# First token group's shared products taken between the expert lists, its second matmuls summed there and held in SBUF

**Profile.** One profiled execution on the slowest core, in us unless ns is written; L12 is line 12 of the kernel. 1 busy time (PEld: TensorE's weight loads), 2 busy tenths in 40 slices (PEclk: granted clock), 3 DMA queues, 4 the chain that ended last, 5 costly groups with the idle time before them and its releaser, 6 DMA issues. The chain is left out here.

```text
span 130.3 us, 2781 instructions
## 1 busy us (share of the span) xinstructions
PE 112.7 (87%) x845; PEld 87.2 (67%) x845; DVE 97.8 (75%) x476; ACT 61.7 (47%) x170; POOL 57.6 (44%) x81
## 2 busy tenths in 40 slices
PE   6999999999999998998885757999999799999400
PEld 2338875786987775786654536787777699999300
DVE  4796598896699989989799876288734189469873
ACT  2186368567279942433441521455364300773651
POOL 2273144665995100000000678758887773006670
PEclk9999999999999999999999995999999999999985
DMA  4990000000079440000000776127311110891044
GB/s 122 361 310 7 0 0 0 5 0 3 0 281 361 159 183 0 0 5 0 5 3 8 219 205 178 42 69 143 52 52 58 53 33 6 283 317 46 0 161 161
DMA packets 9862, 12.66 MB, mean 97 GB/s; under 512 B 1532, under 2 KB 7294, under 8 KB 9842
## 3 DMA queue, kind: packets, MB, share of 16 engines
q1 hardware_dynamic: 6962, 7.02, 16.9%
q0 software_dynamic: 1472, 3.64, 9.9%
q10 hardware_dynamic: 1408, 1.77, 3.8%
HBM read 7.54 MB, written 5.05 MB: 97 GB/s over the span
## 5 line engine op out<-in xcount | busy, mean ns | idle before, releaser
L469 POOL TENSOR_TENSOR rstd<-var,half 128x4 f32<-128x4 f32 x16 | 17.8, 1111 | 27.9 <-DVE var L746 18.7
L517 POOL DMA_INDIRECT xg<-htab,tok x13 | 13.6, 1046 | 33.6 <-DVE tok L1031 30.6
L647 ACT ACTIVATE gu<-bank 128x256 f32<-128x256 f32 x32 | 13.7, 439 | 20.7 <-PE bank L1227 20.7
L1222 PE MATMUL bank<-hT,w1s 128*128 128x256 f32 x64 | 20.6, 404 | 0.0
L1227 PE MATMUL bank<-hT,w3s 128*128 128x256 f32 x64 | 20.2, 398 | 0.0
L1149 PE MATMUL bank<-idle 128*128 128x512 bf16 x53 | 15.1, 440 | 1.3 <-DVE idle L752 1.3
L542 POOL DMA_INDIRECT ytab<-ye,dst x13 | 13.9, 1073 | 4.0 <-issue 3.3
L1263 PE MATMUL bank<-w2m,gu 128*128 128x128 f32 x128 | 14.9, 276 | 0.7 <-issue 0.7
L1263 PEld LDWEIGHTS bank<-w2m,gu 128*128 128x128 f32 x128 | 14.5, 192 | 0.8 <-issue 0.8
L648 ACT ACTIVATE upc<-bank 128x256 f32<-128x256 f32 x32 | 13.7, 439 | 0.0
L1227 PEld LDWEIGHTS bank<-hT,w3s 128*128 128x128 f32 x64 | 11.8, 194 | 1.5
(11 more groups left out here) (173 smaller groups left out, 216.6 us busy)
## 6 DMA issues: line engine op xcount, KB each, us to landing
ytab<-zeros POOLq DMA_DIRECT2D x8, 256.0 KB, 3.8
htab<-h SPq DMA_DIRECT2D x4, 264.0 KB, 2.6
y<-ytab SPq DMA_DIRECT2D x4, 256.0 KB, 5.2
y<-ytab ACTq DMA_DIRECT2D x4, 256.0 KB, 6.0
out<-x_in SPq DMA_DIRECT2D x3, 256.0 KB, 2.1
cst<-in_constants SPq DMA_DIRECT2D x1, 661.5 KB, 6.0
w1e<-in_L_ffn_ew SPq DMA_DIRECT2D x5, 128.0 KB, 2.3
w3e<-in_L_ffn_ew SPq DMA_DIRECT2D x5, 128.0 KB, 2.6
```

The lines of the kernel that those rows point to most:

```text
L469: g_.tensor_tensor(rstd[k][:, q], var[k][:, q], half[:], ALU.pow).then_inc(s_r[k], 1)
L517: g_.indirect_dma_start(out=xg[:, place, :], out_offset=None, in_=htab[:, :], in_offset=bass.IndirectOffsetOnAxis(ap=rows_at, axis=0), bou ...
L647: s_.activation(gu[:, at, half_], bank[UP_BANK[u]][:, 0:256], ACT.Silu)
L1222: t_.matmul(bank[UP_BANK[u]][:, 0:256], w1s[:, k // HB, 128 * (k % HB):128 * (k % HB) + 128], hT[:, at:at + 256], start=True, stop=True)
```

**Old kernel.**

| what | value |
|---|---|
| median of 3 runs | 131.51 us (130.94 to 132.01) |
| profiled execution | 132.19 us, span in the trace 130.3 us |
| busy: PE, DVE, ACT, POOL | 112.7, 97.8, 61.7, 57.6 us |
| shared second matmuls (L1263), PE | 14.9 us, 128 records |
| shared products (L1065), DVE | 9.8 us, 16 of 688 ns |
| copy of 128x256 from PSUM (L648), ACT | 439 ns each |
| gathers (L517) and scatters (L542), POOL | 13 of 1046 ns, 13 of 1073 ns |
| granted TensorE clock, mean | 0.972 |

**Reference program.**

```
x = x + layernorm(attention(layernorm(x)))          # 4 x 512 tokens, D = 128
flat = layernorm(x)                                 # N = 2048 tokens
logits = flat @ gate_w                              # E = 16 experts, top 2 of each token
for each expert in use:                             # at most 320 tokens each
    y = (silu(flat[idx] @ w1) * (flat[idx] @ w3) @ w2) * weight
    out[idx] += y                                   # a scatter-add
shared = mean over 2 shared experts of (silu(flat @ sw1) * (flat @ sw3)) @ sw2
x = x + layernorm(out + shared)
```

**Patch.** The last up moves from the first expert's turn to the lists, and one up's two halves are put around another wait. VectorE takes the four products of group 0 between the token lists, and the second expert's turn takes the next four, so eight are left behind the last expert. TensorE does group 0's second matmuls in four parts of four matmuls, three parts around the fourth expert's prefixes and the last behind the first expert's transposes, all into bank 2. ScalarE copies the sum to SBUF (`held`, over `gu[:, 0, :]`), and TensorE waits for that copy before the first expert's matmuls, which use bank 2. At the end four identity matmuls of `held` stand in place of those sixteen.

```diff
@@ -42,7 +42,7 @@
 AHEAD = 4
 LISTS_AHEAD = 4
 UNROLLED = 8
-IN_SECOND = 4
+IN_LISTS, IN_SECOND = 4, 8
 SCALED = (1, 2)
 BY_SCALAR = 2
 START = 4
@@ -230,6 +230,7 @@
         ye = sb("ye", [128, AHEAD * 3, D])
 
         total = xn[:, :, 0:D]
+        held = gu[:, 0, :]
         res = xs_in
 
         bank = [ctx.enter_context(nc.psum_tensor(f"bank{i}", [128, 512], f32)) for i in range(8)]
@@ -313,6 +314,7 @@
         s_y1 = sem("expert_first_tile_copied")
         s_yl = [sem(f"y{g}_loaded") for g in range(B)]
         s_y3 = sem("choices_added")
+        s_early, s_held = sem("first_group_shared_summed"), sem("first_group_shared_held")
         s_sum = sem("result_summed")
         s_n4, s_fin, s_out = sem("result_normed"), sem("result_ready"), sem("out_written")
         s_v, s_dv = sem("vector_step"), sem("vector_end_step")
@@ -647,7 +649,7 @@
                 s_.activation(gu[:, at, half_], bank[UP_BANK[u]][:, 0:256], ACT.Silu)
                 s_.activation(upc[:, at, half_], bank[UP_BANK[u]][:, 256:512], ACT.Identity).then_inc(s_sil, 1)
 
-            for u in range(HALF_UPS - LATE_UPS):
+            for u in range(HALF_UPS):
                 activate_up(u)
                 if u == BEFORE_SEARCH + 4 * PER_DIGIT - 1:
                     ac.wait_ge(s_kt, 1)
@@ -680,8 +682,8 @@
 
 
             copy_gathered(0, 0)
-            for u in range(HALF_UPS - LATE_UPS, HALF_UPS):
-                activate_up(u)
+            ac.wait_ge(s_early, 1)
+            s_.activation(held, bank[2][:, :], ACT.Identity).then_inc(s_held, 1)
 
             def expert(j, k):
                 hidden(j, k)
@@ -1053,16 +1055,20 @@
             with dv.If(n > 2):
                 compare(2, 0)
             tokens(1, 1)
+
+            def product(at):
+                v.tensor_tensor(gu[:, at, :], gu[:, at, :], upc[:, at, :], ALU.mult).then_inc(s_gu, 1)
+
+            dv.wait_ge(s_sil, 2 * IN_LISTS)
+            product(0), product(1)
             with dv.If(n > 2):
                 with dv.If(n > 3):
                     compare(3, 1)
                 tokens(2, 2)
-                with dv.If(n > 3):
-                    tokens(3, 3)
+            product(2), product(3)
+            with dv.If(n > 3):
+                tokens(3, 3)
             steps = done[0]
-
-            def product(at):
-                v.tensor_tensor(gu[:, at, :], gu[:, at, :], upc[:, at, :], ALU.mult).then_inc(s_gu, 1)
 
             def expert(j, k):
                 if j + LISTS_AHEAD < E:
@@ -1094,7 +1100,7 @@
                     dv.wait_ge(s_es, 2 * j + hb + 1)
                     v.tensor_tensor(gue[:, hb], sile[:, hb], bank[U_BANK[hb]][:, 0:CAP], ALU.mult).then_inc(s_eg, 1)
                 if j == 1:
-                    for at in range(IN_SECOND):
+                    for at in range(IN_LISTS, IN_SECOND):
                         product(at)
                 if j + LISTS_AHEAD < E:
                     with only(dv, n, j + LISTS_AHEAD):
@@ -1326,9 +1332,11 @@
             t_.matmul(bank[6][:, 0:2], cst[:, C_BLOCK:C_BLOCK + 128], tot[:], start=True, stop=True)
             t_.matmul(bank[6][:, 2:4], beforef, tot[:], start=True, stop=True).then_inc(s_eqt, 1)
             up_linear(done_ups + 1), ups(done_ups + 2, done_ups + 3)
+            up_gate(done_ups + 3)
             n = in_use(pe)
             pe.wait_ge(s_R, 1)
             t_.matmul(bank[6][:, 0:CW + 1], deltah[:], R[:], start=True, stop=True).then_inc(s_D, 1)
+            up_linear(done_ups + 3)
             pe.wait_ge(s_Dc, 1)
 
             def prefixes(j, k):
@@ -1342,14 +1350,27 @@
                 last.then_inc(s_G, 1)
 
             prefixes(0, 0)
-            ups(done_ups + 3, done_ups + 4), up_gate(done_ups + 4)
+            up_gate(done_ups + 4)
             prefixes(1, 1)
             up_linear(done_ups + 4), ups(done_ups + 5, done_ups + 6)
             with pe.If(n > 2):
                 prefixes(2, 0)
-            ups(done_ups + 6, HALF_UPS - LATE_UPS)
+            ups(done_ups + 6, HALF_UPS)
+
+            def early_part(k):
+
+                pe.wait_ge(s_gu, k + 1)
+                for t in range(4):
+                    last = t_.matmul(bank[2][:, 128 * t:128 * t + 128], gu[:, k, 128 * t:128 * t + 128], w2m[:, k, :],
+                                     start=t == 0 and k == 0, stop=t == 3 and k == SU - 1)
+                if k == SU - 1:
+                    last.then_inc(s_early, 1)
+
+            pe.wait_ge(s_w2m, 1)
+            early_part(0), early_part(1)
             with pe.If(n > 3):
                 prefixes(3, 1)
+            early_part(2)
 
             def transpose_gathered(j, k):
                 pe.wait_ge(s_gat[k], gathered(j, k))
@@ -1377,10 +1398,11 @@
                                          w2e[:, k, hb, :], start=m == 0 and hb == 0, stop=m == 1 and hb == HB - 1)
                 last.then_inc(s_ed, 1)
 
-            pe.wait_ge(s_sil, HALF_UPS - LATE_UPS)
+            pe.wait_ge(s_sil, HALF_UPS)
 
             transpose_gathered(0, 0)
-            ups(HALF_UPS - LATE_UPS, HALF_UPS)
+            early_part(3)
+            pe.wait_ge(s_held, 1)
 
             def expert(j, k):
                 expert_up(j, k)
@@ -1392,7 +1414,6 @@
 
             repeated(pe, n, expert)
             pe.wait_ge(s_eg, 2 * n + START)
-            pe.wait_ge(s_w2m, 1)
             def down_part(c, k):
                 pe.wait_ge(s_gu, SU * c + k + 1)
                 for t in range(4 * c, 4 * c + 4):
@@ -1401,6 +1422,11 @@
             def downs(c):
                 for k in range(SU):
                     down_part(c, k)
+
+            def early_sum():
+
+                for t in group_tiles(0):
+                    t_.matmul(sum_of(t), ident, held[:, 128 * t:128 * t + 128], start=t == 0, stop=False)
 
             def sums(g):
                 pe.wait_ge(s_y3, g + 1)
@@ -1408,7 +1434,7 @@
                     last = t_.matmul(sum_of(t), ident, y[:, t, :], start=False, stop=t in (3, 7, 11, 13, 15))
                 last.then_inc(s_sum, 1)
 
-            downs(0), downs(1), downs(2)
+            early_sum(), downs(1), downs(2)
             sums(0)
             down_part(3, 0), down_part(3, 1)
             sums(1)
```

**Outcome.** The kernel now needs 1.9% more time.

| | before | after |
|---|---|---|
| median, executions | 131.7 us, 10 (130.94 to 135.9) | 136.07 us, 10 (133.65 to 137.02) |
| profiled execution, its span | 132.19 us, 130.3 us | 135.48 us, 133.7 us |
| mean granted clock of the profiled one | 0.972 | 0.974 |

The ratio after / before is 1.0192, with a 95% interval of 1.0136 to 1.0248; it leaves out the executions that the measurement classes as disturbed, six of the changed kernel's ten, which the median of 136.07 us holds. The lowest times say the same as the ratio: 133.65 against 130.94 us. Mean clocks were 0.985 or 0.986 in the executions of 133.65 to 133.79 us, and 0.953 to 0.965 in all others but the profiled one (0.974).

The account below looks back on a forecast made before the run. The prediction took GpSimd's scatters to bound the first sum as much as TensorE's second matmuls. It summed 131.5 + 0 behind the last expert + 0.4 at the first expert to about 132, predicting 132.2 us, range 130.9 to 133.9.

Parts of the forecast that it names:

- Nothing is gained behind the last expert, as the first sum waits for the scattered rows: Behind the last expert: 2.7 us of TensorE freed, but the first sum still waits for scattered rows; gain about 0.
- The extra work ahead of the first expert makes it 0.7 us later, 0.4 net: Ahead of the first expert: TensorE's added work ends at 82.2 against about 81.5 us; 0.7 later, some 0.3 regained.
- ScalarE's copy with its hand-over: Ahead of the first expert's matmuls: ScalarE's copy into SBUF with its hand-over takes about 0.7 us.
- The other terms: TensorE from 75.11 us: two ups 1.75, four early parts 4 x 0.91, prefixes 0.55, transposes 0.4 us.
- The start before: In the kernel before, the first expert's matmuls, which GpSimd's fifth gather follows, were put at about 81.5 us.
- What lies between the last scatter and the first sum stays as it is: From the last scatter, issued at 107.15 us, to the first sum at 114.38 us: no term for any change.
- TensorE gets back 0.3 us, as its clock does not fall at the lists: At the lists: TensorE stays busy, avoiding the 0.50 clock seen from 78.99 to 81.57 us; gains some 0.3 us.
- The four products fit into VectorE's waits: Between the token lists: VectorE's four moved products, 2.5 us, fit into its waits.
- The clock could fall in the new idle time, to about 133.5 us: Before the first sum: 2.7 us idle halves the clock, about 1.5 us more, 133.5; slower by over 1% given 0.34.

**Why the prediction was wrong.**

The forecast was 132.2 us, in a range of 130.9 to 133.9, with no gain on the path behind the last expert and 0.4 us lost ahead of the experts. The measured median is 136.07 us against 131.7 us, and the ratio 1.0192 (1.0136 to 1.0248). The lowest times are 2.7 us apart, the medians 4.4. All points in the traces are counted from the last list table, which both kernels make before the first expert.

**The main cause is the wait for the held sum ahead of the first expert, which puts off GpSimd's indirect DMAs from the fifth expert's gather on.** The first pair of scattered results is added up 2.13 us later in the changed kernel than before, and from there on both need the same 15.9 us. In the changed kernel TensorE idles 1.32 us at the wait. With that wait moved behind the first half of the first expert, and nothing else changed, GpSimd's first gather for the fifth expert came 1.61 us earlier, and the first pair of scattered results was added up 1.55 us earlier. With TensorE's later idle time filled in both, the wait moved gave 132.18 and 132.19 us in the two executions whose mean clock stayed up (0.981 and 0.982), against 133.35 to 133.76 us on another chip; its other two executions took 133.74 and 133.90 us, and the one of 133.74 us had a fall of the clock at the lists, with its gather late again. With all of the early second matmuls, the copy and the wait taken out the first pair came 3.08 us earlier than in the changed kernel. GpSimd issues its last 16 gathers and scatters with pauses of 0.3 us, so what it loses at the fifth expert is never caught up.

**A second cause comes on top, the clock; that it falls before the sums is shown in one kernel, and argued for the changed one.** The work saved behind the last expert left TensorE idle for 3.13 us. In one trace with about the same idle time (3.21 us, the wait moved) the clock then fell to half for most of the sums: 16 records took 3.19 us against 1.95, and the end came 17.6 us behind the first pair in place of 15.9, so the fall cost 1.7 us. With 14 unused matmuls in the idle time of the changed kernel all four executions took 133.35 to 133.76 us at a mean clock of 0.985 to 0.987, where the changed kernel itself, measured at another time, had 133.65 to 137.02 us and 0.953 to 0.986. Half of its executions lay above 136 us, so if the filling is what made the difference, it is worth about 2.5 us to the median. Not all of that can be the fall before the sums: the changed kernel's traced execution, of 135.48 us, had full clock there and lost its 1.8 us before the last list table, 1.45 of them in 16 records at a clock of 0.50 from 11 us on, long before anything the change touches. No trace shows one of its executions above 136 us. The Trainium skill (TensorE: Matmul & The Clock Gate, "HAM oscillation — how this bites in real kernels") describes the same pattern, a wait for a transfer after which TensorE starts at the low clock. The trace with 3.21 us of idle time agrees; the changed kernel's own trace, with 3.13 us, kept 1.00.

Point by point:

- *Nothing is gained behind the last expert, as the first sum waits for the scattered rows.* Right. The kernel before without those sixteen matmuls at all took 131.95 us beside 132.02 us. TensorE's work and the rows ended together in the trace of before (114.42 and 114.38 us), and did so again with the products moved and no early sums (112.84 and 112.89 us), so taking from TensorE alone could not bring the sum forward.
- *The extra work ahead of the first expert makes it 0.7 us later, 0.4 net.* This step failed, by its size. Counted from the last list table, the first expert's first matmul came 1.44 us later, and the gather for the fifth expert 1.27 us. The term that was mis-sized is ScalarE's copy with its hand-over: 0.7 us in the sum, 1.31 us measured, as 0.68 us passed between the end of the copy (0.61 us) and the first matmul. The other terms, two ups, four early parts, prefixes and transposes, came to 6.34 us in the forecast and took 6.37. The start before was taken as about 81.5 us, where the trace has 81.36. With the wait moved there was no gap, and the matmul followed the early part at once. A likely reading is that TensorE came out of the wait and only then walked into the expert loop, which it otherwise does while its queued matmuls run. The kernel without early sums fits that: there the same matmul waited for another copy by ScalarE, but inside the loop, and started 0.12 us behind its end. The reading was not tried alone.
- *What lies between the last scatter and the first sum stays as it is.* The forecast put it at nothing, without a reason, and this step failed too: the load of the scattered rows started 3.41 us behind the last scatter, before 2.57, and the first pair came 0.85 us later for it. With the 1.27 us above this makes the 2.13 us, where 0.4 were forecast.
- *TensorE gets back 0.3 us, as its clock does not fall at the lists.* Its clock did stay up, and of the 1.44 us at the first matmul 0.17 were won back at the gather. But the comparison was with a trace that was itself late. In two traces of the kernel before with other edits (the first group's second matmuls left out; unused matmuls ahead of the first expert), where the clock had not fallen there, that gather stood 16.68 us behind the list table, against 17.60 in the trace that the forecast used. The change lost 2.19 us against that, and before's quicker executions (130.04 to 130.49 us) were not among the three that were known.
- *The four products fit into VectorE's waits.* Right for VectorE, but the gather that ran under the first of them took 1.49 us in place of 1.00. All five traces with the products at the lists show this, at 1.47 to 1.49 us. In the kernel with the products moved and no early sums the fifth expert's gather stood at 17.20 us, 0.52 later than the undisturbed 16.68. That is the rest of the 2.19, beside the 1.67 us of the early sums and their wait.
- *The clock could fall in the new idle time, to about 133.5 us.* The mechanism was named, as the less likely case, and its price was about right (1.5 us forecast, 1.7 us in the one trace that shows it). It was set on top of too small a loss. How many executions of the changed kernel it made slow is not known.

What stays open: from the last scatter to the start of the later of the two load queues, kernels with the products at the lists took 3.13 to 3.41 us and the others 2.57 to 2.72 us; no run tells why. With the wait moved and the idle time filled, the kernel still took 132.2 us at best, against 130.0 to 130.5 us of before's quicker executions. By the other traces, 0.5 us of these 2 is the slowed gather and some 0.6 this way back; the rest was not followed up. What made the clock fall near 11 us in the changed kernel's trace is not known either.

**What to carry to other kernels.**

Before work is moved from the end into a middle stage, ask what the end waits for: here it was a row of indirect DMAs, and the matmuls taken from beside it were free already. A wait put ahead of a loop cost the wait and 0.68 us more until the first matmul here; put it at the first instruction that truly needs it. And count the idle time that a saving leaves behind as a risk to TensorE's clock, over several executions and not by one trace.

**What the runs showed of the hardware that was not expected.**

- An indirect DMA of GpSimd mostly takes 0.98 to 1.00 us to issue, and at times 1.44 to 1.53 us while VectorE runs products of two SBUF operands (128x512 f32, 0.69 us each). When the products ran earlier, the slow issues came earlier: with the products at the lists it was the third gather (1.47 to 1.49 against 1.00), and in one kernel three scatters in a row (1.49, 1.50, 1.44). The overlap is not enough for it: other scatters under the products took 0.98 to 1.17 us, and two gathers that lay wholly under four products in a row took 1.00 us (early sums left out; first group's second matmuls left out). The Trainium skill (SBUF — State Buffer, "SBUF: two separate sides") says that a VectorE operation with two SBUF inputs and a GpSimd operation that reads SBUF exclude each other at a shared pair of ports; the direction of the slow issues agrees, the two gathers of 1.00 us do not, and no run here separates that from other reasons.
- TensorE's clock after idle time differs from execution to execution: after 3.13 us without work it stayed at 1.00, after 3.21 us it fell, after 2.53 us in another kernel it fell too, and in the kernel before a thin stretch was enough in one trace and not in another. The spread of the executions (130.0 to 135.9 us before, 133.65 to 137.02 us after) goes mostly with the mean clock.
- A wait just ahead of the expert loop cost TensorE 0.68 us between the end of what it waited for and its next matmul; elsewhere this was 0.12 us (the first expert's matmul behind another copy by ScalarE, with the wait inside the loop) and 0.04 us (an expert's second layer behind VectorE).
